# Cutting the messages of a graph layer into two regions at part 108 of 125 in place of part 100

**Trace summary.** How to read it: one execution, slowest core, us unless ns; L and a number is a source line. 1 busy time by engine, 2 the same in 40 slices (tenths; PEclk the granted TensorE clock), 3 DMA queues, 4 the chain that set the end, 5 groups by cost and what they waited for, 6 DMA issues and landing times. The chain is left out here.

```text
span 4486.3 us, 81083 instructions
## 1 busy us (share of the span) xinstructions
PE 3243.4 (72%) x18661; PEld 2697.0 (60%) x18661; DVE 2516.4 (56%) x6068; ACT 1500.0 (33%) x3920; POOL 3095.0 (69%) x3183
## 2 busy tenths in 40 slices
PE   5775544554966378888876888888885777777777
PEld 5765544554963356656655777777763666656665
DVE  8853322333743255554544555555556777777777
ACT  3221111110005334443444444444433444444442
POOL 1657777777722777777767777777763777777773
PEclk7577766777987689999986666666677888888888
DMA  4444367336943122222224444444433555555553
GB/s 132 185 124 137 133 117 118 130 134 217 378 160 137 50 61 63 60 62 62 62 62 118 114 108 113 114 111 112 113 93 102 160 160 162 160 164 161 161 163 91
DMA packets 288242, 567.81 MB, mean 127 GB/s; under 512 B 86169, under 2 KB 109627, under 8 KB 286590
## 3 DMA queue, kind: packets, MB, share of 16 engines
q0 software_dynamic: 114704, 268.05, 22.6%
q1 hardware_dynamic: 162708, 277.50, 20.1%
q10 hardware_dynamic: 10378, 17.13, 1.2%
HBM read 410.30 MB, written 150.02 MB: 125 GB/s over the span
## 5 line engine op out<-in xcount | busy, mean ns | idle before, releaser
L900 POOL DMA_INDIRECT msgs<-work,idx_a x797 | 780.8, 980 | 279.9 <-issue 228.1
L931 POOL DMA_INDIRECT work<-kv_table,idx_a x795 | 760.5, 957 | 279.6 <-issue 277.5
L916 POOL DMA_INDIRECT work<-rel_table,idx_b x721 | 704.0, 976 | 358.6 <-issue 354.3
L931 POOL DMA_INDIRECT work<-gat_table,idx_a x795 | 755.1, 950 | 261.3 <-issue 260.4
L1007 ACT ACTIVATE arena<-iota,dst_local 128x128 f32<-128x128 f32 x1616 | 513.9, 389 | 544.1 <-PE banks L1257 540.5
L1270 PE MATMUL banks<-work,arena 128*128 128x136 f32 x3232 | 639.7, 359 | 31.7 <-DVE work L1699 26.4
L1270 PEld LDWEIGHTS banks<-work,arena 128*128 128x128 f32 x3232 | 576.9, 258 | 97.2 <-issue 81.0
L1443 PE MATMUL banks<-nodes,work 128*128 x1616 | 322.1, 363 | 346.9 <-ACT work L1088 340.6
L1443 PEld LDWEIGHTS banks<-nodes,work 128*128 128x128 f32 x1616 | 283.3, 264 | 391.7 <-issue 391.6
L2043 DVE TENSOR_TENSOR work<-banks,arena 128x512 f32<-128x512 f32 x202 | 139.7, 692 | 526.8 <-PE banks L1443 526.8
L1136 ACT ACTIVATE arena<-iota,dst_local 128x128 f32<-128x128 f32 x808 | 257.5, 390 | 487.0 <-PE banks L1538 481.1
(11 more groups left out here) (356 smaller groups left out, 5711.6 us busy)
## 6 DMA issues: line engine op xcount, KB each, us to landing
work<-msgs SPq DMA_DIRECT2D x105, 516.0 KB
attr<-turned_all SPq DMA_DIRECT2D x204, 256.0 KB
turned_all<-work SPq DMA_DIRECT2D x202, 256.0 KB
w_rel<-turned_all SPq DMA_DIRECT2D x200, 256.0 KB
bn<-rel_table SPq DMA_DIRECT2D x1664, 0.5 KB
bn<-gat_table SPq DMA_DIRECT2D x1408, 0.5 KB
bn<-kv_table SPq DMA_DIRECT2D x1408, 1.0 KB
msgs<-bn SPq DMA_DIRECT2D x1152, 0.5 KB
```

The source lines that it names most:

```text
L900: nc.gpsimd.indirect_dma_start(msgs_all, bass.IndirectOffsetOnAxis(ap=idx_a[:, t:t + 1], axis=0), msg_ring[:, t % SPAN, :], None).then_inc ...
L916: nc.gpsimd.indirect_dma_start(row_ring[:, t % SPAN, :], None, rel_table, bass.IndirectOffsetOnAxis(ap=idx_b[:, t:t + 1], axis=0)).then_in ...
L931: nc.gpsimd.indirect_dma_start(ring[:, t % SPAN, :], None, table, bass.IndirectOffsetOnAxis(ap=idx_a[:, t:t + 1], axis=0)).then_inc(quad_d ...
```

**Old kernel.**

| | before |
|---|---|
| time, median of 3 runs | 4488.18 us (4484.15 to 4489.74) |
| time of the profiled execution | 4488.22 us |
| span of the profiled execution | 4486.3 us |
| GpSimd busy, share of the span | 3095.0 us, 69% |
| TensorE matmul busy | 3243.4 us, 72% |
| VectorE busy | 2516.4 us, 56% |
| ScalarE busy | 1500.0 us, 33% |
| the message scatters (L900) | 797 of them, 780.8 us busy, 980 ns mean |

**Reference program.**

```python
def _L0_gnn_ref(feature, weight, bias, bn_gamma, bn_beta, edge_weight, edge_row, edge_col):
    xw = feature @ weight
    msgs = edge_weight[:, None] * xw[edge_col]
    agg = jax.ops.segment_sum(msgs, edge_row, num_segments=feature.shape[0])
    new_feature = agg + bias
    mean = jnp.mean(new_feature, axis=0)
    var = jnp.var(new_feature, axis=0)
    new_feature = (new_feature - mean) * jax.lax.rsqrt(var + BN_EPS) * bn_gamma + bn_beta
    return feature + jax.nn.relu(new_feature)
...
h = jnp.maximum(_layernorm(x, axis=-1), 0.0)
x = x + _L0_gnn_ref(h, L0_gnn_weight, L0_gnn_bias, L0_gnn_bn_gamma, L0_gnn_bn_beta, edge_weight, src, dst)
```

**Change tried.** One constant is changed: the first region is made of 108 of the 125 parts and the second of 17. What is worked out from it follows: the halves of the two regions go from 82 and 23 to 88 and 17, the quads from 163 and 39 to 175 and 27.

```diff
-P_CUT = 100
+P_CUT = 108
 HALVES_A = -(-(P_CUT * EC // P + NB - 1) // HALF)
 HALVES_B = -(-((E - P_CUT * EC) // P + NB) // HALF)
 TM_A, TM_B = HALVES_A * HALF, HALVES_B * HALF
```

**Outcome.** Change in run time: +0.36%.

| | before | cut at 108 |
|---|---|---|
| time, median of 6 runs each | 4487.62 us (4484.15 to 4494.89) | 4501.81 us (4497.88 to 4510.08) |
| ratio to before, 95% interval | | 1.0036 (1.0024 to 1.0047) |
| span of the profiled execution | 4486.3 us | 4496.1 us |
| GpSimd busy | 3095.0 us | 3096.7 us |
| TensorE matmul busy | 3243.4 us | 3248.4 us |

The kernel became slower by 0.36%, about 16 us by the ratio and 14 us by the medians. No engine's busy time changes by more than 5 us; the time went into the order of the work.

A forecast was written before the change was run, and what follows sets the result against it. Up to the first layer's end GpSimd's scatters bound the kernel; 61 us of them move ahead, the 34 us gap closes, and 105 half-spans end near 1349 us against about 1327 us, 22 us later: 4510 us, range 4499 to 4517 us.

The forecast's parts named there:

- The start: Start of the first region's aggregation: 48 scatters moved ahead of it, 48 x 1.28 = 61 us, so it begins at about 1150 us.
- The gap: Before the second region's first step: the idle stretch waiting for GpSimd's scatters closes, but it is only 34 us.
- The scatters' end: GpSimd's remaining 108 tiles, slowed a little by their tie to the aggregation, end near 1292 us, before the first region's end.
- The pace of the half-spans: Both regions' aggregation: some 73 half-spans at 1.95 us beside scatters, 32 at about 1.8 us; last ends near 1349 us.
- The way to no change: Aggregation with TensorE setting the pace: 105 half-spans at 1.74 us, end near 1333 us, about 4494 us; within 0.2%: chance 0.11.

**Why the prediction was right, and which term was too large.**

**The main cause.** Cutting the messages at part 108 in place of 100 puts 48 more of GpSimd's scatters ahead of the first region's aggregation, which can't start before they have landed. With the old cut and that start held back behind 48 late scatters (and the gate, the wait of late scatters for a share of the first region's sums, shifted by as many), the kernel took 4500.01 us against 4484.95 us, ratio 1.0037, the same as the change (1.0036): the late start is the whole cost, some 14 us. A half-span below is eight tiles of messages, loaded and summed in one step; 105 of them make up the two regions.

**The start.** The prediction put the aggregation's first step near 1150 us, by 48 scatters of 1.28 us, 61 us. It came at 1147.0 us against 1088.8 us, 58 us later. Right, but for 3 us.

**The gap.** It said that the 34 us for which the second region had waited for GpSimd would close and pay a part of this. Right: that wait is 0.23 us now, for TensorE. That the gap pays first, and in full, was shown by holding back the start by 31 us only, with the old cut: ratio 1.0003 (0.9994 to 1.0013), with 13.19 us of the wait left (half-spans of the first region took 1.83 us there, so less than 31 us of it was used up). Once it is used up, a later start is paid nearly in full: with the cut at 116 the first step came another 69 us later, the last 65 us, and the time rose by another 64 us, to 4565.94 us.

**The scatters' end.** It said that the remaining 108 scatters would end near 1292 us, behind their gate and ahead of the first region's end. They ended at 1284 us, and the first region's last step began at 1306.4 us. The error in the scatters' end cost nothing: with the gate taken away they ended at 1272.6 us, the last step stayed at 1339.4 us and the ratio was 1.0038.

**The pace of the half-spans: the term that was too large.** The sum took 73 half-spans at 1.95 us beside the scatters and 32 at 1.8 us, 200 us in all, and put the end of the last near 1349 us, 22 us later than before. Measured: the last step began at 1339.4 us and ended at 1340.9 us, 13.8 us later than before. Of the 8 us between forecast and measured end, 3 us are the earlier start. The rest is the pace beside the scatters: 74 half-spans took 137 us, 1.85 us each, where 1.95 us would have made 144 us; the other 31 took 57 us, about what the sum had. The 1.95 us came from one profile of a stretch that had 34 us of slack behind it. Before, GpSimd set when the second region began, whatever the pace; after, the pace is on the path. A second profile of the kernel before shows 1.88 us there, and its wait for GpSimd grows to 40.57 us, so that the last step begins only 2.2 us later. With 1.88 us the same sum would end near 1345 us: half of the error goes, not all. (The row at 1246.53 us that the prediction took for the first region's last step is L2064; the step's L2061 began at 1246.32 us, which leaves the 1.95 us as it is.)

**The way to no change.** The prediction named it as TensorE setting the pace all along, at 1.74 us for a half-span, with an end near 1333 us. That bound was too low. Where the steps after the change waited for TensorE they came 1.79 us apart, and with neither scatters nor reloads beside them half-spans of the first region took 1.80 us. The 1.74 us rests on 92 matmuls counted in 10 us; 60 us without scatters and reloads hold 539, some 90 in 10 us. With 1.79 us, 105 half-spans behind 1150 us end near 1338 us, 11 us later than before, so even this way would have cost time. The last step ended between that and the forecast, and the time, 4501.81 us, came out between the 4494 us of this way and the 4510 us forecast.

**Why the loads go slower beside the scatters.** In the same 60 us of the first region the DMA share is 1.02 at 379 GB/s with the late scatters and their reloads beside the loads, and 0.89 at 298 GB/s without both; TensorE then has 539 matmuls against 487. Which of the two weighs more no run shows. The Trainium skill, page "DMA: Bandwidth & Descriptors", section "Issuing engines are not separate DMA queues", says that DMAs begun by different engines run on the same 16 DMA engines and interleave there. The trace agrees, with these shares.

**What stays open.** Beside the scatters a half-span takes 1.95 and 1.88 us in the two profiles of the kernel before, and less in each of the five profiles with a later start: 1.83 us with the start alone held back behind 48 scatters, 1.83 us behind 24, 1.85 us with the cut at 108, with the gate and without, and 1.80 us with the cut at 116. Each is one execution. Whether this is spread between executions or the later start itself makes the pace faster isn't settled. Of the 58 us, some 34 to 41 us are the closed gap, and the rest of what was given back, 4 to 10 us, goes with this pace.

**What to carry to other kernels.**

Work that one engine does behind another's stretch is hidden only as long as it stays there: before moving a part of it ahead of the stretch, read the idle gap at the stretch's end, since a delay is free up to that gap (31 us cost nothing here) and paid nearly one for one beyond it (64 us of 69). And a pace read in a stretch that ends with slack need not hold once a change puts it on the path: two profiles gave 1.95 and 1.88 us for a half-span beside the scatters here, and after the change it was 1.85 us. Profile it twice, and put the result in the sum as a range.

**What the runs showed of the hardware.**

When the 16 DMA engines are full (share 1.02), what they move still varies a little from execution to execution of the same program: in the window from 1160 to 1220 us 379 GB/s in one profile of the kernel before and 383 GB/s in the other, and over the whole first region 1.95 and 1.88 us for a half-span. GpSimd's scatters keep their pace meanwhile: in the kernel before 40 in 50 us from 1150 to 1200 us at a share of 1.02, as from 1000 to 1050 us at 0.50.

While TensorE waited for the second region, its granted clock was 0.50, that is 1.2 GHz. In the 10 us in which it then started again the clock was 0.65 on average, and 42 matmuls took 6.26 us, 0.149 us each; at 1.00, that is 2.4 GHz, 539 took 60 us, 0.111 us each (the run without scatters and reloads). The second line below is the restart. By an estimate from these rows, closing the gap thus also saves some 42 x 0.04 = 1.6 us; no run isolates it. Windows of the matmuls L1456 in the kernel before:

```profile
1262.00:1280.00 18.00, 0.00 (x0) 0.00 (x0) 0.50 0.18 51
1280.00:1290.00 10.00, 6.26 (x42) 6.26 (x43) 0.65 0.93 352
```
